# Cross-attention and FFN block: the down products of the last FFN step are held back and ordered by row tile

## The edit

The last batch's loop ends one pass earlier. The down products of the tiles (4,0), (4,1), (5,0) and (5,1) come after all gate and up products; they are done for row tiles 0 and 1 first, then for row tile 2, then for row tile 3, with all of a row tile's held products together. The halves of tile (5,0) also get a buffer of their own. After that VectorE scales and adds row tiles 1, 2 and 3 in turn, and GpSimd adds row tile 0 only.

```diff
-        last_hi = sb("last_hi", [P, L], F16)
-        last_lo = sb("last_lo", [P, L], F16)
+        last_hi = sb("last_hi", [P, 2, L], F16)
+        last_lo = sb("last_lo", [P, 2, L], F16)
...
             for l in range(LT):
-                if l % 2 == 0:
-                    sp.wait_ge(out_done, (NB - 1) * LT + (l // 2 + 1))
+                if l == 0:
+                    sp.wait_ge(out_done, (NB - 1) * LT + 1)
                 else:
-                    sp.wait_ge(odd_out_done, l // 2 + 1)
+                    sp.wait_ge(own_out_done, l)
...
-            for i in range(LT // 2):
-                pool.wait_ge(y_done, (NB - 1) * LT + (i + 1))
-                nc.gpsimd.tensor_tensor(y[:, 2 * i, :], y[:, 2 * i, :], x_all[:, (NB - 1) * LT + 2 * i, :], ALU.add
-                                        ).then_inc(out_done, 1)
+            pool.wait_ge(y_done, (NB - 1) * LT + 1)
+            nc.gpsimd.tensor_tensor(y[:, 0, :], y[:, 0, :], x_all[:, (NB - 1) * LT, :], ALU.add).then_inc(out_done, 1)
...
-                    if b == last and n == IT - 1:
-                        split_fused(b, n // 2, n % 2, last_hi, last_lo)
+                    if b == last and n >= IT - 2:
+                        split_fused(b, n // 2, n % 2, last_hi[:, n % 2, :], last_lo[:, n % 2, :])
...
-            scale_last(0)
-            scale_last(1)
-            scale_last(2)
-            add_residual(1)
-            scale_last(3)
-            add_residual(3)
+            scale_last(0)
+            for l in range(1, LT):
+                scale_last(l)
+                add_residual(l)
...
-                with pe.Fori(1, NJ if b < NB - 1 else NJ - 1) as j:
+                with pe.Fori(1, NJ if b < NB - 1 else NJ - 2) as j:
...
+            gate_up(NB - 1, NJ - 2, 0, NB * IT - 5)
+            down(NB - 1, NJ - 3, 1)
+            gate_up(NB - 1, NJ - 2, 1, NB * IT - 4)
             gate_up(NB - 1, NJ - 1, 0, NB * IT - 3)
             gate_up(NB - 1, NJ - 1, 1, NB * IT - 2)
-            down(NB - 1, NJ - 2, 1)
+
+            def held_rows(l):
+                for q in range(2):
+                    down_rows(l, NJ - 2, q, f_hi[:, q, :], f_lo[:, q, :])
+                down_rows(l, NJ - 1, 0, last_hi[:, 0, :], last_lo[:, 0, :])
 
             pe.wait_ge(f_lo_done, NB * IT - 1)
-            down_rows(0, NJ - 1, 0, f_hi[:, 0, :], f_lo[:, 0, :])
-            down_rows(1, NJ - 1, 0, f_hi[:, 0, :], f_lo[:, 0, :])
+            held_rows(0)
+            held_rows(1)
             pe.wait_ge(f_lo_done, NB * IT)
-            down_rows(0, NJ - 1, 1, last_hi, last_lo)
-            down_rows(1, NJ - 1, 1, last_hi, last_lo)
+            for l in range(2):
+                down_rows(l, NJ - 1, 1, last_hi[:, 1, :], last_lo[:, 1, :])
             for l in range(2, LT):
-                down_rows(l, NJ - 1, 0, f_hi[:, 0, :], f_lo[:, 0, :])
-                down_rows(l, NJ - 1, 1, last_hi, last_lo)
+                held_rows(l)
+                down_rows(l, NJ - 1, 1, last_hi[:, 1, :], last_lo[:, 1, :])
```

More of the change, by code:

```diff
@@ L182, in build_xattn_ffn @@
         residual_done, flaw_filled, flaw_copied = sem("residual_done"), sem("flaw_filled"), sem("flaw_copied")
-        odd_y_done = sem("odd_y_done")
-        odd_out_done = sem("odd_out_done")
+        own_y_done = sem("own_y_done")
+        own_out_done = sem("own_out_done")
         out_landed = sem("out_landed")
@@ L600, in split_fused @@
                 dve.wait_ge(f_hi_done, b * IT + j * 2 + q + 1)
-                nc.vector.tensor_tensor(f_lo[:, q, :] if lo is None else lo[:], fused[:, q, :],
-                                        f_hi[:, q, :] if hi is None else hi[:], ALU.subtract).then_inc(f_lo_done, 1)
+                nc.vector.tensor_tensor(f_lo[:, q, :] if lo is None else lo, fused[:, q, :],
+                                        f_hi[:, q, :] if hi is None else hi, ALU.subtract).then_inc(f_lo_done, 1)
             def fuse(b, n, hi=None, lo=None):
@@ L672, in scale_last @@
                 nc.vector.tensor_tensor(y[:, l, :], acc_bank[l][:], down_s[:], ALU.mult
-                                        ).then_inc([y_done, odd_y_done][l % 2], 1)
+                                        ).then_inc(own_y_done if l else y_done, 1)
             def add_residual(l):
-                dve.wait_ge(odd_y_done, l // 2 + 1)
+                dve.wait_ge(own_y_done, l)
                 nc.vector.tensor_tensor(y[:, l, :], y[:, l, :], x_all[:, last * LT + l, :], ALU.add
-                                        ).then_inc(odd_out_done, 1)
+                                        ).then_inc(own_out_done, 1)
             scale_last(0)
-            scale_last(1)
-            scale_last(2)
-            add_residual(1)
-            scale_last(3)
-            add_residual(3)
+            for l in range(1, LT):
+                scale_last(l)
+                add_residual(l)
         @block.scalar
@@ L815, in gate_silu @@
                 act.wait_ge(fused_done, b * IT + n + 1)
-                nc.scalar.activation(f_hi[:, q, :] if hi is None else hi[:], fused[:, q, :], ACT.Copy
+                nc.scalar.activation(f_hi[:, q, :] if hi is None else hi, fused[:, q, :], ACT.Copy
                                      ).then_inc(f_hi_done, 1)
@@ L845, in _ @@
                 for n in range(IT):
-                    gate_silu(b, n, last_hi if b == NB - 1 and n == IT - 1 else None)
+                    gate_silu(b, n, last_hi[:, n % 2, :] if b == NB - 1 and n >= IT - 2 else None)
                     if norm_at is not None and n in (norm_at, norm_at + 1):
```

## The computation

```python
def _quantized_matmul(x, w, scale):
    wq = w.astype(jnp.float8_e4m3fn).astype(x.dtype)
    y = jnp.einsum('bsi,io->bso', x, wq)
    return y * scale
gate = jax.nn.silu(_quantized_matmul(x, gate_w, gate_scale))   # 512 -> 1536
up = _quantized_matmul(x, up_w, up_scale)                      # 512 -> 1536
fuse = gate * up
return _quantized_matmul(fuse, down_w, down_scale)             # 1536 -> 512

x = x + _L0_xattn_ref(_layernorm(x, axis=-1), ctx_1024, ...)
x = x + _L0_ffn_ref(_layernorm(x, axis=-1), ...)
```

## The kernel as it stood

| what | value |
|---|---|
| time, median of 3 runs | 350.38 us (350.29 to 350.81) |
| the profiled execution's own time | 350.09 us |
| its span in the trace | 348.3 us |
| TensorE busy | 342.3 us, 98% of the span |
| VectorE busy | 214.2 us, 62% |
| ScalarE busy | 179.4 us, 52% |
| GpSimd busy | 133.9 us, 38% |
| chain that ended last, by engine | TensorE 94%, VectorE 5% |
| store of a row tile of the last batch, issue to landing | 2.0 us (256 KB) |

### One profiled run, no edit

One profiled execution on the slowest core, in us unless ns is written; L12 is line 12 of the kernel. 1 busy time (PEld: TensorE's weight loads), 2 busy tenths in 40 slices (PEclk: granted clock), 3 DMA queues, 4 the chain that ended last, 5 costly groups with the idle time before them and its releaser, 6 DMA issues.

```text
span 348.3 us, 4334 instructions
## 1 busy us (share of the span) xinstructions
PE 342.3 (98%) x1425; PEld 159.4 (46%) x1425; DVE 214.2 (62%) x341; ACT 179.4 (52%) x270; POOL 133.9 (38%) x95
## 2 busy tenths in 40 slices
PE   8999999999999999999999999999999999999994
PEld 6454545445444444444444444444444444444441
DVE  0699897897968887646556546654653453233235
ACT  2578785696646763434477365455733323322230
POOL 1076643641000100206069825715983039970003
PEclk9999999999999999999999999999999999999998
DMA  7999795923601002200000220000013002510003
GB/s 260 426 417 410 298 398 198 358 72 75 224 11 54 0 0 67 54 0 0 2 1 0 55 68 0 1 0 0 0 44 76 2 0 90 196 75 0 0 2 120
DMA packets 17869, 35.30 MB, mean 101 GB/s; under 512 B 2112, under 2 KB 10560, under 8 KB 16064
## 3 DMA queue, kind: packets, MB, share of 16 engines
q1 hardware_dynamic: 17568, 34.76, 27.9%
q10 hardware_dynamic: 288, 0.39, 0.3%
HBM read 26.75 MB, written 4.19 MB: 89 GB/s over the span
## 4 chain that ended last, share of the span: by engine, by line
PE 94%; DVE 5%; issue 0%; DVEq 0%
PE bank L950 24%; PE bank L951 24%; PE bank L906 13%; PE bank L960 12%; PE bank L959 12%; PE bank L873 4%; PE bank L883 4%; PE bank L892 2%; PE bank L913 1%; DVE attnT L672 1%; DVE ctxT L481 1%; DVE part L402 1%; DVE x_all L474 1%; DVE attnT L677 1%; DVE magic L431 0%; DVE up_q L446 0%
## 5 line engine op out<-in xcount | busy, mean ns | idle before, releaser
L596 DVE SCALAR_TENSOR_TENSOR attn<-bank,scales,attn 128x512 f32<-128x512 f32 x48 | 36.0, 750 | 79.3 <-PE bank L951 76.8
L950 PE MATMUL bank<-hT_hi,gate_q 128*128 128x512 f16 x192 | 72.8, 379 | 0.0
L951 PE MATMUL bank<-hT_lo,gate_q 128*128 128x512 f16 x192 | 72.8, 379 | 0.0
L950 PE MATMUL bank<-hT_hi,up_q 128*128 128x512 f16 x192 | 72.8, 379 | 0.0
L951 PE MATMUL bank<-hT_lo,up_q 128*128 128x512 f16 x192 | 72.8, 379 | 0.0
L816 ACT ACTIVATE f_hi<-attn 128x512 f16<-128x512 f32 x47 | 29.6, 630 | 83.0 <-DVE attn L596 83.0
L959 PE MATMUL bank<-down_q,f_hi 128*128 (+1 forms) x188 | 71.3, 379 | 0.0
L960 PE MATMUL bank<-down_q,f_lo 128*128 (+1 forms) x188 | 71.3, 379 | 0.0
L601 DVE TENSOR_TENSOR f_lo<-attn,f_hi 128x512 f16<-128x512 f32 x47 | 44.9, 955 | 30.6 <-ACT f_hi L816 30.6
L906 PE MATMUL bank<-attnT,xT 128*128 128x512 f32 x128 | 56.5, 593 | 0.1
L813 ACT ACTIVATE attn<-bank,scales 128x512 f32<-128x512 f32 x48 | 32.7, 680 | 45.5 <-PE bank L951 45.5
(11 more groups left out here) (88 smaller groups left out, 382.8 us busy)
## 6 DMA issues: line engine op xcount, KB each, us to landing
raw<-in_w_all SPq DMA_DIRECT2D x18, 512.0 KB, 8.3
column<-in_w_cols SPq DMA_DIRECT2D x6, 1024.0 KB, 10.2
x_all<-in_x_rows SPq DMA_DIRECT2D x4, 1024.0 KB, 12.1
xT<-in_x_cols SPq DMA_DIRECT2D x4, 1024.0 KB, 8.1
ctxT<-ctxT SPq DMA_DIRECT2D x64, 64.0 KB, 2.0
out_x<-x_all SPq DMA_DIRECT2D x12, 256.0 KB, 2.0
ctxT<-in_ctx_cols SPq DMA_DIRECT2D x7, 256.0 KB, 6.0
out_x<-attnT SPq DMA_DIRECT2D x4, 256.0 KB, 2.0
```

The source lines that it names most:

```text
L596: nc.vector.scalar_tensor_tensor(fused[:, q, :], gu_bank[q][1][:], col(scales, j * 2 + (IT + q)), silu[:, q, :], ALU.mult, ALU.mult).then_ ...
L950: mm(dst[:], lhsT, hT_hi[:, (b % 2) * KT + k, :], start=(k == 0), stop=False)
L951: t = mm(dst[:], lhsT, hT_lo[:, (b % 2) * KT + k, :], start=False, stop=(k == KT - 1))
```

## A guess before measuring

It took TensorE's gapless products, then VectorE's scalings and adds, then the store to bound the kernel's end. With TensorE and the store unchanged and VectorE ending 0.8 us sooner, 350.38 - 0.8 = 349.58 us, range 349.2 to 350.1.

## Measured

New time over old: 0.9975, so close to no change.

The changed kernel takes 349.88 us (median of 22 runs, 349.07 to 350.50) against 350.68 us for the kernel before in the same measurement (22 runs, 349.97 to 351.50). The ratio is 0.9975, 95% interval 0.9968 to 0.9982: faster by 0.25% (0.18 to 0.32%).

A forecast was written before the change was run, and what follows sets the result against it.

The forecast's parts named there:

- TensorE's own time unchanged: Product stream up to the last product: no product added or removed, last low half ready in time, last product still at 343.11.
- The loss of 1.3 us: TensorE leaving the loop one pass sooner loses more than the four slots gained: 350.9 us; chance of slower 0.06.
- The sum of 0.8 us: Kernel's tail: VectorE's last add ends at about 345.0 instead of 345.78, taking 0.8 us off 350.38.
- The bound of 0.2%: Limit between faster and unchanged; forecast gain 0.23%; chances 0.58 faster by over 0.2%, 0.36 within it.
- VectorE free when the last row tile arrives: Tail: VectorE scales and adds row tile 2 by 343.4 and is free when tile 3 arrives at 343.63.
- An undisturbed last add of 0.69 us: VectorE's last residual add takes 0.69 us instead of 1.03, GpSimd having finished near 342; at 1.03 the time is 349.93.
- The store behind it stays as long: After VectorE's last add: the store keeps its length, so nothing is gained or lost there.

## Review

### Why the prediction was right, and what it left out

**The main cause.** The new order of the down products makes the whole gain. With the new product order and the old residual adds (GpSimd adds row tiles 0 and 2) the kernel took 349.74 us against 350.67 us before, ratio 0.9978 (0.9969 to 0.9987); the full change has 0.9975 (0.9968 to 0.9982). The new adds in the old product order made it slower, 351.18 us, ratio 1.0019 (1.0009 to 1.0029). The order completes row tiles 0 and 1 earlier by 1.7 us, and row tile 2 by 0.86 us, relative to the last product. So VectorE comes to the last row tile 0.53 us after the last product's start instead of 0.93, GpSimd is no longer in the way of the last add (0.69 us instead of 1.03), and the first store leaves 1.24 us before the last product's start instead of 0.49 us after it.

**TensorE's own time unchanged: right.** The prediction had the last low half ready in time and no product lost at the earlier loop exit. From the first FFN product to the last it is 248.64 us before and 248.63 us after. The loss of 1.3 us that it named as the way to a slower kernel did not appear. One reading of the edit was loose: it said that four more steps (a tile's two products for one row tile) per row tile move behind the gate and up products; it is one per row tile, four in all. The eight products and 1.73 us that it worked with are those of four in all, so the sum doesn't suffer.

**The sum of 0.8 us: right.** It was the end of VectorE's last add, 345.78 before and about 345.0 forecast. Measured from the last product's start the add ends at 1.94 us instead of 2.67, a gain of 0.73; from the last add's end to the span's end another 0.10 came off, where the prediction had nothing. That fits the stores: before, the last two ran as one stream, now the last one's data move alone; it was not tried by itself. The medians differ by 0.80 us, and the interval (0.18 to 0.32%) reaches from 0.6 to 1.1 us, so the sum is confirmed within that, and the agreement to the hundredth is luck. The bound of 0.2%, on which the prediction hung its chances, lies inside the interval.

**VectorE free when the last row tile arrives: right in size, wrong in reason, and so by luck.** The prediction let VectorE finish row tile 2 by 343.4 and start the last scaling 0.52 us after the last product's start; it started 0.53 us after. But VectorE was busy without a gap until then, because its first add took 1.33 us, where the prediction had allowed for 1.03. With the new product order and the old residual adds VectorE was idle before the last scaling and started it 0.41 us after the product. So the way from product to scaling was taken 0.11 us too long, VectorE's own end with row tile 2 about 0.3 us too early, and the two errors met at nearly the same time. VectorE's longer queue costs the changed kernel about 0.12 us of tail in the trace; in the times (349.88 and 349.74 us) the two kernels can't be told apart.

**An undisturbed last add of 0.69 us: right.** It was 0.69 us. The prediction spoke of an add that GpSimd stretches; the traces show one that stands still. In the kernel before, GpSimd's two adds took 1.27 and 1.71 us and ended at 343.57 and 345.24, and VectorE's two adds ended 0.55 and 0.54 us after them, at 344.12 and 345.78. These are the rows of GpSimd's adds and of VectorE's first add before the change (the second stands with the page before):

```profile
L394 POOL TENSOR_TENSOR attnT<-attnT,x_all x2: 1272/1492/1711, 342.3 to 343.5; 128x512 f32<-128x512 f32 x2
343.27 0.85 DVE L677 TENSOR_TENSOR attnT<-attnT,x_all 128x512 f32<-128x512 f32 x1
```

In the changed kernel VectorE's first add stood beside GpSimd's for longer, took 1.33 us, and ended 0.55 us after it again: the end follows GpSimd's end, however long the two ran side by side. With GpSimd's add of row tile 2 left out of the kernel before, the last add fell from 1.03 to 0.69 us with nothing else changed ahead of it. The Trainium skill, "SBUF — State Buffer", section "Who interferes with whom", says that a VectorE instruction with two SBUF inputs contends with a GpSimd instruction that reads SBUF, and calls the port that they share an exclusive lock. The traces agree: 0.54 to 0.55 of the add's 0.69 us lie behind GpSimd's end. For an add of this size that starts while GpSimd's runs, the estimate from these rows is GpSimd's end plus 0.55 us, not a fixed 1.03.

**"The store behind it stays as long": true of the changed kernel, but a limit was missed.** With the adds of row tiles 1 and 2 left out of the kernel before, VectorE ended 1.84 us after the last product's start, sooner than the changed kernel's 1.94, and the time was still 350.30 us, ratio 0.9992 (0.9979 to 1.0005), against 0.9975 (0.9968 to 0.9982); in its trace the end came 0.37 us sooner, not 0.83. The four stores of 256 KB ran as one stream of about 400 GB/s, which is 2.6 us for 1.05 MB, and the span ended 4.3 us after the first store's issue. In the kernel before, the first store was issued at 343.60 us, so by that figure (an estimate) the span could not have ended before about 347.9 us, 0.4 under its 348.3. By this estimate the whole 0.83 us of tail could be had only because row tile 0 is complete earlier and the first store leaves at 341.70 us; no run held the first store back in the new order to test it. The prediction's sum needed this and didn't ask for it; its 0.8 us held because the product order moves both limits at once.

### What to carry to other kernels

At the end of a kernel that is bound by TensorE, order the last products by output tile, so that the work behind each tile but the last can run beside the products of the next; this cost TensorE nothing here (248.63 us against 248.64), where the held products also covered the wait for their last operand. Cost such a tail by three chains and not one: the engine that finishes the tiles, the engine that it can block, and the stores as one stream from the first store on. Moving small operations between the two engines behind it, VectorE and GpSimd, made no difference that these runs could tell once the order was right, and cost 0.19% (0.09 to 0.29%) in the old order.

### What the runs showed of the hardware

- VectorE's add of two SBUF tensors (128x512, f32) takes 0.69 us alone; started during GpSimd's add it ends 0.54 to 0.55 us after GpSimd's end, in five places of four kernels (two in the kernel before, one each in the changed kernel, with the new adds in the old order, and without GpSimd's add of row tile 2). The reverse holds as well: GpSimd's add takes 1.27 us alone, and 1.71 and 1.64 us where VectorE's add stood in its way, ending 1.12 and 1.13 us after VectorE's. VectorE's scalings, which read one operand from PSUM, kept their 0.68 to 0.69 us beside GpSimd's add.
- Four stores of 256 KB issued within 1.4 us ran as one stream of about 400 GB/s, and the longest time from issue to landing grew from 2.1 us (the kernel before) to 2.6.
- From the start of the last product of a sum to the start of VectorE's work on it is 0.41 to 0.42 us where VectorE stood idle for a later row tile's sum (three places), and 0.51 to 0.52 us for the first row tile's sum (all six kernels). Why the first is longer was not tried.
